# One gathered tile in 32 moved to row fetches on SyncE and ScalarE, with a ring of eight slots

## What was changed

In layers two and three the ring grows from `RING` = 4 to `SLOTS` = 8 slots. The last tile of the last step of each turn is no longer gathered by GpSimd: SyncE fetches rows 0 to 63 of it and ScalarE rows 64 to 127, one DMA of 256 bytes for a row, with the source number loaded from SBUF into a register, eight numbers at a time. A new input, `src_singles`, holds those source numbers. TensorE waits for five more semaphores in such a step. Layers zero and one keep their way of working.

```diff
+SINGLE = 8
+SLOTS = 2 * RING
+ROUNDS = SUPERS // SLOTS
...
+        def gather_rows(pool, idx, idx_in, table, dest, landed, used, ring=RING, last_tiles=K):
+
+            for i in first_then_loop(pool, SUPERS // ring):
+                for r in range(ring):
+                    s = ring * i + r
+                    hold(pool, used, s - ring + 1)
                     hold(pool, idx_in[r], 16 * i + 16)
-                    for k in range(K):
+                    for k in range(last_tiles if r % RING == RING - 1 else K):
...
+        def single_rows(eng, kind, wanted, table, dest, slot, turn, parts, in_place):
+
+            for first in range(parts.start, parts.stop, SINGLE):
+                _, nodes = nc.values_load_multi_w_load_instructions(
+                    wanted[0:1, bass.ds(turn * P + first, SINGLE)], engines=[kind], min_val=0, max_val=NP - 1,
+                    skip_runtime_bounds_check_because="identifiers of nodes are smaller than the table")
+                for p, node in enumerate(nodes):
+                    eng.dma_start(dest[first + p:first + p + 1, slot, K - 1, :],
+                                  table[bass.ds(node, 1), :]).then_inc(in_place, 16)
...
+                rows_of = sb(ph, f"h_rows{layer}", [P, SLOTS, K, F])
...
+                sp_parts = (slice(0, 24), slice(24, 48), slice(48, 64))
+                act_parts = (slice(64, 96), slice(96, P))
...
+                            for r in range(SLOTS):
+                                half, q = r // RING, r % RING
+                                if not first:
+                                    load_index(i, r)
+                                if q == 0:
+                                    hold(sp, seg_done, SLOTS * i + RING * half - RING)
+                                if q < len(sp_parts):
+                                    single_rows(sp, mybir.EngineType.SP, wanted, table, rows_of, RING * half + RING - 1,
+                                                2 * i + half, sp_parts[q], single_in[half][q])
...
+                        gather_rows(pool, idx, idx_in, table, rows_of, landed, seg_done, SLOTS, K - 1)
...
+                                    hold(act, seg_done, RING * turn - RING)
+                                    for q, at in enumerate(act_parts):
+                                        single_rows(act, mybir.EngineType.Activation, wanted, table, rows_of,
+                                                    RING * half + RING - 1, turn, at, single_in[half][3 + q])
...
+                                if r % RING == RING - 1:
+                                    for q, at in enumerate(sp_parts + act_parts):
+                                        many = 16 * (at.stop - at.start)
+                                        hold(pe, single_in[r // RING][q], many * i + many)
+                                    hold(pe, landed[r], (LANDED - 16) * i + LANDED - 16)
+                                else:
+                                    hold(pe, landed[r], LANDED * i + LANDED)
```

More of the change, by code:

```diff
@@ L41 @@
 LANDED = 16 * K
-assert SUPERS % RING == 0
+SINGLE = 8
+SLOTS = 2 * RING
+ROUNDS = SUPERS // SLOTS
+assert SUPERS % SLOTS == 0
 assert GROUPS % 2 == 0 and J % CHUNKS == 0 and PAD_NODE + P <= NP <= PACK * P and HALF <= P
@@ L57, in first_then_loop, with gnn_kernel @@
         yield i
-def gnn_kernel(nc, x_in, src_steps, src_cols, dst_cols, edge_t, w0bd, w1ab, w1c, w2x, wihx, whx,
+def gnn_kernel(nc, x_in, src_steps, src_singles, src_cols, dst_cols, edge_t, w0bd, w1ab, w1c, w2x, wihx, whx,
                w21, b21, w22, b22, eps_in, wl3, wr3b, out):
@@ L1334, in _ @@
                     dve.reciprocal(rcnt[:, :], rcnt[:, :]).then_inc(cnt_max, 1)
+        def single_rows(eng, kind, wanted, table, dest, slot, turn, parts, in_place):
[6 more added lines that the diff above has]
+                                  table[bass.ds(node, 1), :]).then_inc(in_place, 16)
         def edge_sums(layer, table):
             with ExitStack() as ph:
-                idx = sb(ph, f"idx{layer}", [P, RING, K], I32)
-                rows_of = sb(ph, f"h_rows{layer}", [P, RING, K, F])
+                idx = sb(ph, f"idx{layer}", [P, SLOTS, K], I32)
+                rows_of = sb(ph, f"h_rows{layer}", [P, SLOTS, K, F])
                 rel = sb(ph, f"rel{layer}", [P, K])
@@ L1356, in edge_sums @@
                                                  "own_kept"))
-                idx_in = [sem(f"l{layer}_idx_in{r}") for r in range(RING)]
-                landed = [sem(f"l{layer}_landed{r}") for r in range(RING)]
+                wanted = sb(ph, f"wanted{layer}", [1, TURNS * P], I32)
+                wanted_in = sem(f"l{layer}_wanted_in")
+                single_in = [[sem(f"l{layer}_single_in{half}_{q}") for q in range(5)] for half in range(2)]
+                sp_parts = (slice(0, 24), slice(24, 48), slice(48, 64))
+                act_parts = (slice(64, 96), slice(96, P))
+                idx_in = [sem(f"l{layer}_idx_in{r}") for r in range(SLOTS)]
+                landed = [sem(f"l{layer}_landed{r}") for r in range(SLOTS)]
                 cleared, iota_set, rel_ready, hot_ready, seg_main, seg_done, acc_done, segx_hot, segx_done = (
@@ L1364, in _, with load_index @@
                     def _(sp):
-                        load_indices(sp, idx, idx_in, landed)
+                        def load_index(i, r):
+                            hold(sp, landed[r], (LANDED - 16 * (r % RING == RING - 1)) * i)
+                            sp.dma_start(idx[:, r, :], src_steps[bass.ds(SLOTS * i + r, 1), :, :].rearrange("s p k -> p (s k)")
+                                         ).then_inc(idx_in[r], 16)
+                        for i in first_then_loop(sp, ROUNDS):
+                            first = isinstance(i, int)
+                            if first:
+                                for r in range(SLOTS):
+                                    load_index(i, r)
+                                sp.dma_start(wanted[:, :], src_singles).then_inc(wanted_in, 16)
+                                sp.wait_ge(wanted_in, 16)
+                            for r in range(SLOTS):
+                                half, q = r // RING, r % RING
+                                if not first:
+                                    load_index(i, r)
+                                if q == 0:
[3 more added lines that the diff above has]
+                                                2 * i + half, sp_parts[q], single_in[half][q])
                     @block.gpsimd
                     def _(pool):
-                        gather_rows(pool, idx, idx_in, table, rows_of, landed, seg_done)
+                        gather_rows(pool, idx, idx_in, table, rows_of, landed, seg_done, SLOTS, K - 1)
                     @block.vector
@@ L1401, in _ @@
                         dve.wait_ge(cleared, 1)
-                        for i in first_then_loop(dve, TURNS):
-                            for r in range(RING):
-                                s = RING * i + r
+                        for i in first_then_loop(dve, ROUNDS):
+                            for r in range(SLOTS):
+                                s = SLOTS * i + r
                                 b = r % 2
@@ L1413, in _ @@
                                 one_hots(b, rel).then_inc(hot_ready, 1)
-                                if layer == 2 and r == 3:
-                                    add_own(i)
+                                if layer == 2 and r % RING == 3:
+                                    add_own(2 * i + r // RING)
                                 cols = acc_t[0:F, bass.ds(base, P)]
@@ L1435, in _ @@
                         def _(act):
[L1437 to L1440, removed]
+                            act.wait_ge(wanted_in, 16)
+                            for i in first_then_loop(act, ROUNDS):
+                                for half in range(2):
+                                    turn = 2 * i + half
+                                    hold(act, pair_turned, turn)
+                                    nc.scalar.activation(h_pair[:, :, :], h_nm[:, bass.ds(2 * turn, 2), :],
+                                                         ACT.Copy).then_inc(pair_staged, 1)
+                                    hold(act, seg_done, RING * turn - RING)
+                                    for q, at in enumerate(act_parts):
+                                        single_rows(act, mybir.EngineType.Activation, wanted, table, rows_of,
+                                                    RING * half + RING - 1, turn, at, single_in[half][3 + q])
                     if layer == 3:
@@ L1444, in _ @@
                         def _(act):
[L1446 to L1455, removed]
+                            act.wait_ge(wanted_in, 16)
+                            for i in first_then_loop(act, ROUNDS):
+                                for half in range(2):
+                                    turn = 2 * i + half
```

(26 more changed lines are left out.)

## What the kernel has to compute

```python
h = maximum(layernorm(x), 0)
# layer two
neigh = segment_sum(h[src], dst, 12500)
x = x + maximum(((1 + eps) * h + neigh) @ W1 + b1, 0) @ W2 + b2
# layer three, after another layernorm
agg = segment_sum(h[src], dst, 12500)
x = x + relu(agg / maximum(cnt, 1) @ W_l.T + b_l + h @ W_r.T)
```

## Baseline

| what | value |
|---|---|
| median of three runs | 11427.24 us (11414.65 to 11436.91) |
| profiled execution, its own time | 11434.09 us |
| its span in the trace | 11432.3 us |
| POOL busy | 7472.8 us (65%) |
| PE busy | 5913.2 us (52%) |
| DVE busy | 3267.4 us (29%) |
| ACT busy | 634.5 us (6%) |
| L938, gathers into h_rows, 3328 of them | 3165.0 us busy, mean 951 ns, 1857.8 us idle before them |
| L1490, matmuls of the sums, 6656 records | 1473.0 us busy, 3301.3 us idle before them |

### Its profile

How to read it: one execution, slowest core, us unless ns; L and a number is a source line. 1 busy time by engine, 2 the same in 40 slices (tenths; PEclk the granted TensorE clock), 3 DMA queues, 4 the chain that set the end, 5 groups by cost and what they waited for, 6 DMA issues and landing times. The chain is left out here.

```text
span 11432.3 us, 125440 instructions
## 1 busy us (share of the span) xinstructions
PE 5913.2 (52%) x34164; PEld 5484.0 (48%) x34165; DVE 3267.4 (29%) x4806; ACT 634.5 (6%) x1574; POOL 7472.8 (65%) x6820
## 2 busy tenths in 40 slices
PE   5666666666656777777777333333333333333334
PEld 5655665666556667666677222222223222222224
DVE  9334333333343222222223311111112211111111
ACT  2000000000010000000001000000000000000000
POOL 1888888888875555555555666666665566666665
PEclk6555555555556666666667655565556555555555
DMA  2333333333342111111111111111111111111111
GB/s 70 20 20 20 20 20 20 20 20 20 20 57 47 33 34 33 33 33 33 32 33 24 29 22 23 23 23 23 23 23 19 32 23 22 22 23 23 23 23 29
DMA packets 685173, 310.49 MB, mean 27 GB/s; under 512 B 593728, under 2 KB 597738, under 8 KB 684730
## 3 DMA queue, kind: packets, MB, share of 16 engines
q0 software_dynamic: 399360, 218.53, 17.2%
q1 hardware_dynamic: 284183, 90.59, 3.6%
q10 hardware_dynamic: 1572, 0.67, 0.0%
HBM read 223.94 MB, written 85.35 MB: 27 GB/s over the span
## 5 line engine op out<-in xcount | busy, mean ns | idle before, releaser
L938 POOL DMA_INDIRECT h_rows<-h_tab,idx x3328 | 3165.0, 951 | 1857.8 <-issue 954.9
L1490 PE MATMUL ps_seg<-hot,h_rows 128*64 128x128 f32 x6656 | 1473.0, 413 | 3301.3 <-DVE hot L1375 2923.0
L738 POOL DMA_INDIRECT parts_tab<-total,row_at x1664 | 2563.8, 1541 | 702.6 <-issue 501.3
L1490 PEld LDWEIGHTS ps_seg<-hot,h_rows 128*64 128x64 f32 x6656 | 1320.7, 221 | 3442.1 <-issue 1811.3
L938 POOL DMA_INDIRECT a_rows<-a_tab,idx x1664 | 1582.4, 951 | 1184.4 <-DVE pre L1088 631.2
L1419 DVE TENSOR_TENSOR acc_t<-acc_t,ps_seg 64x128 f32 x416 | 116.5, 280 | 3630.1 <-remote 1412.6
L1110 PE MATMUL ps_seg<-hot,act_rows 128*65 128x128 f32 x3328 | 745.4, 407 | 508.2 <-ACT act_rows L1183 414.0
L1110 PEld LDWEIGHTS ps_seg<-hot,act_rows 128*65 128x65 f32 x3328 | 656.6, 221 | 549.7 <-issue 543.2
L650 PE MATMUL ps_dst<-identb,relb 128*128 128x128 bf16 x1672 | 216.3, 310 | 1042.0 <-DVE relb L586 1042.0
L666 PE MATMUL ps_tot<-msg,same 128*128 128x64 f32 x3328 | 669.2, 385 | 97.9 <-issue 97.9
L666 PEld LDWEIGHTS ps_tot<-msg,same 128*128 128x128 f32 x3328 | 639.2, 295 | 146.6 <-issue 146.6
(11 more groups left out here) (184 smaller groups left out, 5917.0 us busy)
## 6 DMA issues: line engine op xcount, KB each, us to landing
h_rows<-h_tab,idx POOLq DMA_INDIRECT x3328
edge<-edge_t SPq DMA_DIRECT2D x208, 132.0 KB
parts_tab<-total,row_at POOLq DMA_INDIRECT x1664
a_rows<-a_tab,idx POOLq DMA_INDIRECT x1664
parts_tab<-acc_t SPq DMA_DIRECT2D x3, 3360.0 KB
idx<-src_steps SPq DMA_DIRECT2D x624, 4.0 KB
u_win<-u_tab SPq DMA_DIRECT2D x208, 32.0 KB
b_win<-b_tab SPq DMA_DIRECT2D x208, 32.0 KB
```

The lines of the kernel that those rows point to most:

```text
L738: pool.indirect_dma_start(parts_tab[:, :], bass.IndirectOffsetOnAxis(ap=row_at[:, b, k:k + 1], axis=0), total[:, b, k, :], None, compute_o ...
L938: pool.indirect_dma_start(dest[:, r, k, :], None, table[:, :], bass.IndirectOffsetOnAxis(ap=idx[:, r, k:k + 1], axis=0)).then_inc(landed[r ...
L1490: last = pe.matmul(ps_seg[0:F, b, 0, :], rows_of[:, r, k, :], hot[:, b, k, :], start=(k == 0), stop=(k == K - 1))
```

## Timing with the edit

Slower: a run takes 15.3% more time than it did.

The changed kernel takes 13,176.08 us in the median of eight runs (13,164.88 to 13,189.3), against 11,424.87 us before: the ratio is 1.1533, with an interval of 1.1521 to 1.1546. That is 1,751 us more, or 16.8 us for each of the 104 turns of layers two and three. The profiled execution spans 13,157.4 us.

What follows compares the result with a forecast made beforehand. The prediction took GpSimd's row gathers and the wait behind them to bound layers two and three; with SyncE then setting the pace, 47.3 - 42.8 = 4.5 us over 104 turns saves 468 us, giving 10,960 us, range 10,540 to 11,620.

Steps and rivals of the forecast that it cites:

- The cost of the row fetches: Layers two and three, SyncE: 64 row fetches at 0.60 us and four index loads make 40.8 us a turn.
- the right pacemaker: Layers two and three: SyncE sets the pace at about 42.8 us a turn, ScalarE close behind; GpSimd needs 38.9 us.
- the two prices of the sum: SyncE's queue, layers two and three: 0.60 us a row fetch, and a guessed 0.25 us a group of register loads.
- The prediction's strongest way to the slower side: SyncE, layers two and three: register loads at 1.2 us a group, 50.4 us a turn, near 11,750 us; slower 0.34.
- The expected gain of the ring: GpSimd, layers two and three: eight slots cover the landing latency, so the stand of 7.7 us a turn vanishes.

## Afterwards

### Why the prediction was wrong

The forecast was 10,960 us, a gain of 468; measured were 13,176 us, a loss of 1,751. Two of its steps failed.

**The cost of the row fetches: the step that decides the outcome.** The prediction took 0.60 us for a row fetch on SyncE, from two neighbouring DMAs in layer one, and 42.8 us for the whole of SyncE's work in a turn of four steps. It named the right pacemaker. The trace after shows SyncE's queue without a wait and GpSimd standing 25.9 us a turn for index loads that are queued behind the row fetches. But a turn took 63.7 us, and the 64 rows in it 16.51 + 12.56 + 27.49 = 56.6 us, 0.88 us a row with the register loads between them. The main cause is that SyncE's instructions are stretched while GpSimd issues gathers: a row takes three instructions of 37, 29 and 225 ns when GpSimd is quiet, and amid its gathers each of the three took about 700 ns in the median of seven rows; amid the unbroken gathers at the head of layer two a row took 3.6 us. With most of the gathers left out, and every row fetch and every instruction of SyncE kept, a turn took 38.1 us and the kernel 10,561 us. So the 25.6 us between 38.1 and 63.7 come with the gathers, and with few of them about the prediction's 42.8 was even too much. ScalarE, forecast to stand close behind, issued its 64 rows in 49 us of a turn. The trace of the kernel before had it. GpSimd gathers in layer one too, and the pair of DMAs that gave the price started 2.1 us after its last gather had ended. Two of the five such pairs from 4000 to 4060 us stand 1.29 us apart, twice the price; the one below started 0.4 us after the last gather:

```profile
4043.63 0.95 POOL L938 DMA_INDIRECT a_rows<-a_tab,idx  x1 [0.30 <-issue]
...
4044.97 0.36 SPq L981 DMA_DIRECT2D edge<-edge_t  x1
...
4046.26 0.01 SPq L982 DMA_DIRECT2D b_win<-b_tab  x1
```

Measured in quiet, the two prices of the sum miss in opposite directions: a row costs 0.41 us undisturbed, not 0.60, and a load of eight registers not 0.25 us but about 1 us, as 16 rows with one load between them took 7.34 us with most gathers left out (15 x 0.41 + 0.23 for the last + 0.96). "DMA: Bandwidth & Descriptors" of the Trainium skill, in the section "Latency and other measured facts", gives a floor of about 600 ns for a tensor_load; the record of such a load of eight registers here is 689 ns (the median of three in the changed kernel), which agrees.

The prediction's strongest way to the slower side, 50.4 us a turn through dear register loads, was right in sign and not in cause. Its 1.2 us a load was near the measured 1 us, but eight such loads cost about 8 us a turn without gathers about, and the row fetches beside them less than was forecast.

**The expected gain of the ring.** The prediction read GpSimd's stand of 3.85 us as landing latency that eight slots would cover, worth 7.7 us a turn. With the ring of eight alone the kernel took 11,418.7 us against 11,347.2 of the kernel before on the same chip, and the stand stayed at 3.6 us in sixteen gathers. The 37.6 us between the last gather of a step and its addition, in the kernel before, were not landing time for the most part. TensorE waits for the rows ahead of the matmuls of that step, and the trace of the kernel before records these matmuls from 6380.32:

```profile
6380.32 3.35 PE L1490 MATMUL ps_seg<-hot,h_rows 128*64 128x128 f32 x16 [2.17 <-issue]
```

The addition comes 31 us later. The end of a step on TensorE comes late while GpSimd issues: with the ring of eight a step was added 46 us after the start of its matmuls amid an unbroken run of gathers, and with most gathers left out the steps looked at were added 3.9 us after it. More slots let GpSimd issue longer at the head of a layer; after that it waits for TensorE's late end of a step again, and so they do not take the pause away.

**A rival that fell.** The loop body of SyncE holds 455 instructions, by the trace's records, and the packets of instructions say that it is fetched again and again: 686 against 31 before. "Runtime: NRT & Kernel Launch" of the Trainium skill, in the section "Instruction fetch mechanics", says that an engine holds its instructions in a small memory refilled in blocks of 256 instructions, and that a branch to a block which is not there waits for a fetch. The trace agrees as far as the fetches go. They don't carry the loss: with the rows alone on a ring of four the body is half as long, the packets fall to 44, and 64 rows still took 66 us; with most gathers left out the packets stay at 685, and the rows are fast.

The two halves of the change work on each other: the rows alone make the kernel 2,690 us slower, the ring alone changes it by under 1%, and both together lose 1,751 us. The 64 rows of a turn took SyncE 66.0 us on the ring of four and 56.6 us on the ring of eight. By the code the ring of eight lets the fetches begin a turn earlier; that this is the reason was not tested.

Open stays what it is in GpSimd's issuing that holds up SyncE, ScalarE and TensorE. A quarter of the bytes changed little (13,032 us), so it isn't the amount of data; whether it is the number of rows or the gather instruction itself was not tried. The trace after has a hint. The first eight of the 24 rows from 7518.05, in the timeline of SyncE from 7518 to 7522:

```profile
7518.05 3.19 SPq L1337 DMA_DIRECT2D h_rows<-h_tab  x8
```

They went at the quiet pace, though GpSimd gathered from 7519.08; the 24 together took 16.51 us. So the stretching sets in some 2 us after the first gather is issued, which would suit the gathers' transfers better than their issue. No run separates the two.

### What to carry to other kernels

Price the work that goes to another engine's queue in a stretch in which the rest of the kernel runs as it will run, not from two quiet rows: here the same row cost 0.41 us in quiet, 0.88 us in the mean of a turn and 3.6 us amid an unbroken run of GpSimd's gathers. A queue whose engine shows as idle isn't free, and what stands behind the new work in it, here the index loads, inherits its delay. Before a ring is deepened, look at whether the data or the consumer is late: matmuls recorded long before their result is used say that the data had come.

### What was not expected of the hardware

While GpSimd issues indirect gathers one after another, register operations and moves on SyncE that take 29 to 37 ns in quiet took about 700 ns in the median of the rows looked at, and a row fetch 3.6 us in place of 0.41 in the worst stretch. A step on TensorE that ends 3.9 us after its first matmul with few gathers about was added 46.2 us after it (6387.26 to 6433.43) amid an unbroken run of them, with the ring of eight alone. A quarter of the gathered bytes took a turn only from 63.7 to 62.1 us.
